# Key factors moved from the features to the scale of the tanh over the scores

### Which function is being tuned?

```python
def _head_rmsnorm(x, gamma):
    norm = jnp.linalg.norm(x, axis=-1, keepdims=True)
    normed = x / jnp.maximum(norm, 1e-12)
    scale = (gamma + 1.0) * DIM_HEAD ** 0.5
    return normed * scale[None, :, None, :]
...
q = _head_rmsnorm(q, q_gamma)
k = _head_rmsnorm(k, k_gamma)
sim = jnp.einsum('bhid,bhjd->bhij', q, k)
sim = jnp.tanh(sim / SOFTCLAMP) * SOFTCLAMP
sim = sim * DIM_HEAD ** (-0.5)
attn = jax.nn.softmax(sim, axis=-1)
out = jnp.einsum('bhij,bhjd->bhid', attn, v)
```

### What was edited?

The keys are transposed unscaled. Their head factors go into a buffer of their own, rnk, and each tanh reads one head's factors as its per-partition scale. As a scale belongs to one head and one chunk of 128 keys, the one tanh over 128x1024 becomes four over 128x256. The constant DH / CLAMP is folded into the sum of squares before the power. The step a_scale is left for the queries alone, and the transposes of the keys wait for the copies from PSUM instead of the scaled keys. The first tanh of a block waits for the factors. In ORDER the a_scale steps of the keys are gone.

```diff
--- before.py
+++ after.py
@@ -90,17 +90,17 @@
...
-    a_qk:0,0,0 a_qk:0,0,1 f_turn_x a_qk:0,1,0 f_project f_scores:0 f_scores:1 a_scale:0,0,0 a_qk:0,1,1
-    f_turn:0 a_v:0 a_scale:0,0,1 f_turn:1 f_scores:2 a_v:1 f_scores:3 f_values:0 a_scale:0,1,0 f_values:1
-    a_pairs:0,0,0 f_turn:2 a_scale:0,1,1 a_pairs:0,0,1 f_turn:3 f_values:2 a_pairs:0,1,0 f_values:3
+    a_qk:0,0,0 a_qk:0,0,1 f_turn_x a_qk:0,1,0 f_project f_scores:0 f_scores:1 a_scale:0,0 a_qk:0,1,1
+    f_turn:0 a_v:0 a_scale:0,1 f_turn:1 f_scores:2 a_v:1 f_scores:3 f_values:0 f_values:1
+    a_pairs:0,0,0 f_turn:2 a_pairs:0,0,1 f_turn:3 f_values:2 a_pairs:0,1,0 f_values:3
...
@@ -204,7 +204,8 @@
         parg_a = sb("parg_a", [P, 2])
         prs_a = sb("prs_a", [P, 2])
         ss = sb("ss", [P, 2, 2 * H])
-        rn = sb("rn", [P, 2, 2 * H])
+        rn = sb("rn", [P, 2, H])
+        rnk = sb("rnk", [P, 2, 2, H])
         rd_a = sb("rd_a", [P, 2, 4])
         xa = sb("xa", [P, T, D])
 
@@ -290,7 +291,7 @@
         squared = Signal("squared", 2 * T)
         ss_ready = Signal("ss_ready", 2 * T)
         rn_ready = Signal("rn_ready", 2 * T)
-        qk_normed = Signal("qk_normed", 2 * T)
+        q_normed = Signal("q_normed", T)
         pairs_psum = Signal("pairs_psum", 8)
         qT_ready = Signal("qT_ready", 4)
         kT_ready = Signal("kT_ready", 4)
@@ -449,7 +450,12 @@
 
                 pool.wait_ge(ss_ready.sem, ss_ready.at(i, 4 * b + 2 * part + t + 1))
                 heads = slice(part * H, part * H + H)
-                pool.tensor_tensor(rn[:, t, heads], ss[:, t, heads], half_neg[:, 0:H], ALU.pow).then_inc(rn_ready.sem, 1)
+                if part:
+                    if i:
+                        pool.wait_ge(tanh_done.sem, tanh_done.at(i - 1, HP * (b + 1)))
+                    pool.tensor_tensor(rnk[:, b, t, :], ss[:, t, heads], half_neg[:, 0:H], ALU.pow).then_inc(rn_ready.sem, 1)
+                else:
+                    pool.tensor_tensor(rn[:, t, :], ss[:, t, heads], half_neg[:, 0:H], ALU.pow).then_inc(rn_ready.sem, 1)
 
             def power(i, k):
                 rows = 2 if k == 0 else 1
@@ -517,12 +523,12 @@
 
                 if part == 0 and half == 0:
                     pe.wait_ge(v_copied.sem, v_copied.at(i, 2 * (2 * b + 2)))
-                    pe.wait_ge(qk_normed.sem, qk_normed.at(i, 4 * b + 2))
+                    pe.wait_ge(q_normed.sem, q_normed.at(i, 2 * b + 2))
                 elif part == 0:
                     pe.wait_ge(qT_ready.sem, qT_ready.at(i, 2 * b + 1))
                 elif half == 0:
                     pe.wait_ge(qT_ready.sem, qT_ready.at(i, 2 * b + 2))
-                    pe.wait_ge(qk_normed.sem, qk_normed.at(i, 4 * b + 4))
+                    pe.wait_ge(raw_copied.sem, raw_copied.at(i, 2 * (4 * b + 4)))
                 else:
                     pe.wait_ge(kT_ready.sem, kT_ready.at(i, 2 * b + 1))
                 for n in range(HALF):
@@ -795,8 +801,14 @@
                     act.wait_ge(ss_ready.sem, ss_ready.at(i, 4 * (g // HP) + 4))
                 if g % HP >= 3:
                     act.wait_ge(o_psum.sem, o_psum.at(i, g - 2))
-                act.activation(pT[:, g % 3].rearrange("p a b c -> p (a b c)"), banks(2 * (g % 2), 2), ACT.Tanh,
-                               scale=DH / CLAMP).then_inc(tanh_done.sem, 1)
+                if g % HP == 0:
+                    act.wait_ge(rn_ready.sem, rn_ready.at(i, 4 * (g // HP) + 4))
+                for e in range(2):
+                    head = 2 * (g % HP) + e
+                    for kc in range(2):
+                        last = act.activation(pT[:, g % 3, e, kc, :], bank(2 * (g % 2) + e)[:, kc * SEQ:kc * SEQ + SEQ],
+                                              ACT.Tanh, scale=rnk[:, g // HP, kc, head:head + 1])
+                last.then_inc(tanh_done.sem, 1)
                 if g % HP:
                     exponent(i, g - 1)
 
@@ -942,13 +954,16 @@
                 sums = ss[:, t, part * H:part * H + H]
                 dve.wait_ge(squared.sem, squared.at(i, q + 1))
                 link(chain_a, i, dve.tensor_reduce(sums, sq[:, t, :].rearrange("p (h d) -> p h d", d=DH), AX_X, ALU.add))
-                dve.tensor_scalar(sums, sums, 1e-24, None, ALU.max).then_inc(ss_ready.sem, 1)
-
-            def a_scale(i, b, part, t):
-                dve.wait_ge(rn_ready.sem, rn_ready.at(i, 4 * b + 2 * part + t + 1))
-                v = raw[:, t, part * INNER:part * INNER + INNER].rearrange("p (h d) -> p h d", d=DH)
-                dve.tensor_tensor(v, v, rn[:, t, part * H:part * H + H].unsqueeze(2).broadcast_to([P, H, DH]), ALU.mult)\
-                   .then_inc(qk_normed.sem, 1)
+                if part:
+
+                    dve.tensor_scalar(sums, sums, 1e-24, (CLAMP / DH) ** 2, ALU.max, ALU.mult).then_inc(ss_ready.sem, 1)
+                else:
+                    dve.tensor_scalar(sums, sums, 1e-24, None, ALU.max).then_inc(ss_ready.sem, 1)
+
+            def a_scale(i, b, t):
+                dve.wait_ge(rn_ready.sem, rn_ready.at(i, 4 * b + t + 1))
+                v = raw[:, t, 0:INNER].rearrange("p (h d) -> p h d", d=DH)
+                dve.tensor_tensor(v, v, rn[:, t, :].unsqueeze(2).broadcast_to([P, H, DH]), ALU.mult).then_inc(q_normed.sem, 1)
 
             def a_pairs(i, b, part, half):
                 if part == 1:
```

More of the change, by code:

```diff
@@ L100 @@
     m_down:0,6 m_up:0,8 a_values:7 m_down:0,7 a_turn:1 a_turn_out:0 a_turn_out:1 m_down:0,8 l_norm a_out:0
-    a_qk:1,0,0 l_turn_x a_qk:1,0,1 a_qk:1,1,0 l_project a_scale:1,0,0 a_qk:1,1,1 l_scores:0 a_v:2 l_scores:1
-    a_v:3 a_pairs:1,0,0 a_scale:1,0,1 l_theta:0 l_exp:0 a_pairs:1,0,1 l_theta:1 a_scale:1,1,0 l_turn:0
-    a_scale:1,1,1 l_exp:1 l_values:0 l_turn:1 a_pairs:1,1,0 l_values:1 a_pairs:1,1,1 l_turn_out l_out
+    a_qk:1,0,0 l_turn_x a_qk:1,0,1 a_qk:1,1,0 l_project a_scale:1,0 a_qk:1,1,1 l_scores:0 a_v:2 l_scores:1
+    a_v:3 a_pairs:1,0,0 a_scale:1,1 l_theta:0 l_exp:0 a_pairs:1,0,1 l_theta:1 l_turn:0
+    l_exp:1 l_values:0 l_turn:1 a_pairs:1,1,0 l_values:1 a_pairs:1,1,1 l_turn_out l_out
     a_scores:8 a_scores:9 l_norm2 a_scores:10 m_turn_x:1 a_values:8 m_router:1 m_top_a:1 m_up:1,0
```

### What does the profiler show before the change?

How to read it: one execution, slowest core, us unless ns; L and a number is a source line. 1 busy time by engine, 2 the same in 40 slices (tenths; PEclk the granted TensorE clock), 3 DMA queues, 4 the chain that set the end, 5 groups by cost and what they waited for, 6 DMA issues and landing times.

```text
span 3296.6 us, 49966 instructions
## 1 busy us (share of the span) xinstructions
PE 2966.7 (90%) x19680; PEld 2514.3 (76%) x19680; DVE 2169.4 (66%) x5623; ACT 1461.4 (44%) x2305; POOL 489.2 (15%) x246
## 2 busy tenths in 40 slices
PE   5899999999999999999998999989899998999977
PEld 4677777877777877777877778877777877777765
DVE  4467676676767667676676766667676676767655
ACT  3445454444544344354444544355454354445322
POOL 1211111011111011111011111011111011111000
PEclk8899899898999999899999999999999899999968
DMA  2000000000000000000000000000000000000000
GB/s 96 4 1 2 6 3 6 2 1 6 3 6 3 3 4 2 6 3 6 2 2 6 2 6 3 2 4 3 6 3 6 1 3 6 3 6 1 2 3 4
DMA packets 19400, 19.22 MB, mean 6 GB/s; under 512 B 1120, under 2 KB 17888, under 8 KB 19040
## 3 DMA queue, kind: packets, MB, share of 16 engines
q1 hardware_dynamic: 19168, 16.03, 1.5%
HBM read 11.84 MB, written 4.19 MB: 5 GB/s over the span
## 4 chain that ended last, share of the span: by engine, by line
PE 77%; DVE 10%; ACT 8%; issue 2%; POOL 2%; DMA 0%; SPq 0%; POOLq 0%; DVEq 0%; ACTq 0%
PE PS L480 26%; PE PS L560 14%; PE PS L738 11%; PE PS L546 5%; PE PS L532 5%; PE PS L645 4%; PE PS L580 4%; POOL prs L457 2%; PE PS L570 2%; PE PS L622 2%; PE PS L631 2%; DVE ss L944 1%; ACT arena L821 1%; ACT pT L772 1%; ACT arena L768 1%
## 5 line engine op out<-in xcount | busy, mean ns | idle before, releaser
L891 ACT ACTIVATE arena<-PS 128x512 f32<-128x512 f32 x400 | 238.5, 596 | 662.6 <-PE PS L480 662.2
L560 PEld LDWEIGHTS PS<-vx,pT 128*128 128x128 f32 x4096 | 493.2, 193 | 40.0 <-issue 20.5
L560 PE MATMUL PS<-vx,pT 128*128 128x65 f32 x4096 | 497.6, 275 | 4.8 <-DVE arena L966 3.3
L738 PE MATMUL PS<-WF,arena 128*128 128x128 f32 x3200 | 414.4, 279 | 3.3 <-DVE xr L1180 1.7
L452 POOL TENSOR_TENSOR rn<-ss,half_neg 128x16 f32<-128x16 f32 x128 | 375.3, 2950 | 277.3 <-DVE ss L945 277.3
L738 PEld LDWEIGHTS PS<-WF,arena 128*128 128x128 f32 x3200 | 384.3, 192 | 41.8 <-issue 29.2
L480 PE MATMUL PS<-xTh,WH 128*128 128x512 f32 x864 | 384.7, 445 | 26.1 <-DVE xTh L990 19.9
L1159 DVE SCALAR_TENSOR_TENSOR arena<-arena,PS 128x512 f32<-128x512 f32 x400 | 275.1, 688 | 200.7 <-ACT arena L891 197.5
L457 POOL TENSOR_TENSOR prs<-parg,half_neg 128x8 f32<-128x8 f32 (+1 forms) x64 | 74.6, 1166 | 2090.2 <-DVE parg L1047 969.8
L798 ACT ACTIVATE pT<-PS 128x1024 f32<-128x1024 f32 x256 | 258.4, 1021 | 278.0 <-PE PS L546 276.8
L1180 DVE SCALAR_TENSOR_TENSOR xr<-PS,comb,xr 128x128 f32<-128x128 f32 x1024 | 287.6, 343 | 109.3 <-PE PS L738 108.6
(11 more groups left out here) (150 smaller groups left out, 4595.4 us busy)
## 6 DMA issues: line engine op xcount, KB each, us to landing
xin<-in_x SPq DMA_DIRECT2D x32, 128.0 KB, 2.1
out_x<-xr SPq DMA_DIRECT2D x16, 256.0 KB, 2.3
arena<-in_wr SPq DMA_DIRECT2D x7, 512.0 KB, 6.3
WF<-in_wf SPq DMA_DIRECT2D x1, 2240.0 KB, 14.5
arena<-in_wr SPq DMA_DIRECT2D x2, 578.0 KB, 7.3
arena<-in_wr SPq DMA_DIRECT2D x1, 196.0 KB, 7.7
arena<-in_wr SPq DMA_DIRECT2D x1, 144.0 KB, 6.2
VEC<-in_vec SPq DMA_DIRECT2D x1, 128.0 KB, 3.3
```

What stands on the lines that cost most here:

```text
L560: last = pe.matmul(bank(A_OUT)[:, c0:c0 + DH + 1], pT[:, g % 3, e, kc, qc * P:qc * P + P], vx[:, kc, 2 * j + e, :], start=(kc == 0), stop= ...
L738: last = pe.matmul(bank(B_ONE)[:, t * P:t * P + P], hid[:, s % 4, t * P:t * P + P], WF[:, m.down_col(s):m.down_col(s) + D], start=(j == 0) ...
L891: act.activation(th[:, s % 2, :], bank(B_TWO), ACT.Tanh, scale=0.5).then_inc(m.th_ready.sem, 1)
```

### What were the times without the change?

| | before |
|---|---|
| time, median of 3 runs | 3300.08 us (3298.72 to 3314.1) |
| profiled execution, its own time | 3298.42 us |
| its span | 3296.6 us |
| granted TensorE clock, mean | 0.948 |
| TensorE matmul busy | 2966.7 us (90%) |
| TensorE weight load busy | 2514.3 us (76%) |
| VectorE busy | 2169.4 us (66%) |
| ScalarE busy | 1461.4 us (44%) |
| GpSimd busy | 489.2 us (15%) |

### What happened to the run time?

The edit cost 1.3% of the run time.

The changed kernel took 3348.86 us (median of 4 runs, 3342.35 to 3355.0) beside 3303.89 us for the kernel before (4 runs, 3298.72 to 3314.1): ratio 1.0132, 95% interval 1.0099 to 1.0165, about 44 us slower. Of the kernel before, one further run (8945.52 us at a mean clock of 0.368) is left out of every comparison. The profiled execution has a span of 3345.8 us against 3296.6 us, 49.2 us more.

What follows compares the result with a forecast made beforehand. The prediction took TensorE, busy 90% of the span, to carry most of the chain of waits, so the change counts only where TensorE waits. Sum: 3300 - 12 + 26 + 4 = 3318 us, range 3288 to 3348.

Steps and rivals of the forecast that it cites:

- 12 us back: Between projections and transposes: half of 128 per-head VectorE scalings removed, at most 11 us directly, some through the shorter queue.
- 26 us lost at the heads of the blocks: Heads of 32 blocks: scores and first values wait longer for tanh and exponential, 18 to 35 us, taken as 26.
- 4 us of slower matmuls: TensorE: matmuls that run at the lower granted clock behind the new idle time, 4 us added.
- The forecast's 0.55 us: ScalarE in the attention loop: each pair of heads costs about 0.55 us more, 141 us over 256 pairs.
- the 1.1 us that the forecast named as the most: Head of a block: the first values, behind two tanhs and an exponential, wait up to 1.1 us longer.
- the 18 us that the forecast took as the least for all heads: Heads of all 32 blocks: longer waits cost 18 to 35 us together.
- absorbs the loss wholly, not in part: Second block of a unit: the normalisation wait, 33.4 us over 33 times, was forecast to absorb a part.
- the cost mostly hides: Middle of the loop: expert matmuls stand between scores and values, TensorE waits for the exponential only 1.5 us in all.
- 3.7 us for a scaled query or key: Between projections and transposes: TensorE's waits for the scaling, 3.7 us, counted in the at most 11 us directly back.
- 7.2 us for a copy thought to be queued behind a scaling: TensorE's wait for a VectorE copy that can be queued behind a scaling, 7.2 us, counted in the at most 11 us.

### Why was the prediction right in direction and too small in size?

Forecast were 3318 us, 18 us slower; measured were 3348.86 us, 44 us slower. The forecast was the sum of three terms: 12 us back from the scalings taken off VectorE, 26 us lost at the heads of the blocks, where scores and values wait for tanh and exponential, and 4 us of slower matmuls.

**The main cause** is the longer ScalarE time per pair of heads: one tanh of 1.02 us became four of 1.57 us in all, and ScalarE stands in line between scores and values and ahead of the experts' gate. It accounts for half of the growth. A unit (512 tokens, four stages) takes 196.31 instead of 194.66 us when each stage is taken at the shortest length that it repeats, 24.8 us over 15 units, of 49.2 us between the two profiled executions; the other half is clock, below. With the keys still scaled as before, but the tanh split into four with a per-partition scale, both experts' stages had the changed kernel's shortest lengths within 0.1 us. That kernel took 3348 us, ratio 1.013, but with a wide interval (1.003 to 1.023) and with other shares of the lower clock, so the stages show the cause and not the total. Of the 0.55 us, 0.19 are the three extra instructions (four with a constant scale take 1.21 us) and 0.36 are the per-partition operand, 0.09 us each. The forecast's 0.55 us, read from four exponentials of that shape with such an operand, held.

**The 26 us** came out in size (24.8 us), but by luck, as the place was wrong. At the head of the first block of a unit the loss is 1.06 us, nearly the 1.1 us that the forecast named as the most, about 16 us in all, less than the 18 us that the forecast took as the least for all heads. At the head of the second block it is nil: TensorE waits there for the experts' normalised inputs anyway, and that wait absorbs the loss wholly, not in part. The remaining 0.6 us a unit, 9 us in all, is in the middle of the second block, where the forecast said that the cost mostly hides. It does so for the attention's own chain, but the tanh of the experts' gate queues behind the longer tanh and the exponential, and the gate's next matmul starts 0.54 us later than it did, 0.45 us of it a wait. With a constant scale and only the last six pairs of each block split, this stage alone grew (67.88 instead of 67.69 us); with only the first two split, only the first block's stage did (50.73 instead of 50.37 us).

**The 12 us back** failed as waits. They were read from waits that name VectorE: 3.7 us for a scaled query or key, and 7.2 us for a copy thought to be queued behind a scaling. At their shortest both small attentions take what they took (45.27 and 31.3 us) with 2.2 us less VectorE work in each. All three waits that make up the 3.7 us lie in the first 155 us; in the changed kernel 1.9 us are left there, for scaled queries, and the wait for the copies that takes over grew from 3.4 to 4.5 us, so 0.7 us came back. The wait for the other copy doesn't follow the scalings: it is 18.0 us in the kernel without them and with one tanh, and 14.5 us in the kernel before with key factors of one.

**The 4 us for the clock** is the term mis-sized most. Between the profiled executions the time beyond the shortest stage lengths grew by 24.4 us: 8.3 us in 15 units, 12.4 us at the start, up to the first unit's first small attention, and 3.7 us in the tail, the last unit, where the two kernels execute the same instructions. The start has changed instructions too, but its waits are nearly the same and its matmuls are busy 13.2 us longer, at a mean clock of 0.79 instead of 0.85. With the tanh split at a constant scale the start took 153.6 us against 155.1 us before, so the split alone doesn't lengthen it. The two kernels with a per-partition scale have the longest starts, 167.5 us and, with the keys scaled as before, 184.8 us at a clock of 0.70, where the other six profiled kernels took 149.9 to 156.2 us. With one profiled run each, that the scale brings this is not shown. Here is how much the clock does, in the kernel before, the same stage of two units:

```profile
753.60:805.40 51.80, 44.58 (x243) 37.44 (x243) 28.43 (x49) 23.91 (x49) 13.15 (x6) 0.77 0.02 6
954.80:1000.10 45.30, 35.75 (x245) 29.31 (x243) 28.33 (x49) 23.49 (x49) 13.19 (x6) 0.96 0.02 7
```

The same work takes 51.8 us at a mean clock of 0.77 and 45.3 us at 0.96. Within the first of them many stretches show a granted clock of 0.50, that is 1.2 GHz, or 1.00, 2.4 GHz. The first fall comes 18 us into the stage, of which TensorE was busy for 12.3 us at a clock of 0.97 to 1.00, and such falls are not in every unit. The Trainium skill, "TensorE: Matmul & The Clock Gate", Part 1, describes these two states, with the lower one as what idleness leads to. The traces agree in the two levels; that idleness is what lowers the clock here was not isolated by a run.

What stays open is why the changed kernel is in the lower state for longer (mean clock 0.940 to 0.943 in four runs; before 0.933 to 0.953 in 22, of which 20 have 0.944 or more). That the change caused it was not shown: kernels with smaller changes had both more and less of it (beyond the shortest lengths, in 15 units, 86.6 us with the split at a constant scale and 24.6 us with key factors of one, against 58.9 us in the changed kernel and 50.6 us before). Nor is it settled that the removal is worth nothing to the clock. With the scalings left out and one tanh, the kernel took 3251.41 us; with them kept but multiplying by one, which gives the same values, 3272.72 us; the kernel before took about 3300 us. The three have the same shortest stage lengths within 0.1 us, so these gaps are clock, and whether the missing work or chance made the first is open.

### What carries over to other kernels?

Taking work from an engine pays only if the path ends in it at equal conditions: the 78 us taken off VectorE gave nothing in the shortest length of any stage, while half a microsecond a pair on ScalarE, which both the attention and the experts queue for, cost 25 us. Folding a factor into an activation's per-partition scale isn't free when it forces one instruction per group of columns: price the extra instructions and the operand (here 0.06 and 0.09 us each), and look for whatever else stands behind them in that engine's order. Where the granted clock varies, compare the shortest length that each stage repeats; totals may differ by 1% on the clock alone (one kernel here ran from 3301 to 3381 us).

### What did the runs show of the hardware beyond that?

- With key factors of one in place of the computed ones, every instruction kept and one small memset more at the start, the kernel was 0.6% faster (ratio 0.9936, 0.99 to 0.9972) on this one core, mostly by less time at the lower clock: in the profiled runs 24.6 instead of 50.6 us beyond the shortest stage lengths. The second experts' stage of a unit became 0.06 us shorter even at a granted clock of 1.00 (67.63 against 67.69 us). No run explains how, nor separates the values from the memset.
- The stage lengths form patterns: in the changed kernel units of 201.0 and 198.3 us alternate from the fourth on with few exceptions, in the one with neither the key scalings nor the split every unit but the first takes 194.4 to 194.7 us. In the kernel before lengths of 194.7, 198.0 and 201.2 us mix. A change of half a microsecond per unit may thus move a kernel from one pattern to another and cost or save far more than itself; that this is what happened is not shown.
